# The order of batch 0's first transfers and of the late weight loads in an attention and mixture-of-experts block

## What was changed

SyncE's queue writes batch 0's shift row as zeros early, and rewrites it later only if the bound fails. The 13 late weight loads move from ahead of `stack_ones(0)` and q's copies to behind the near copies. Of k's near copies, ScalarE's queue issues parts 0 and 1 ahead of its modulation copies, and SyncE's queue issues part 2. The write of the modulation rows to DRAM moves ahead of the far copies. GpSimd doubles batch 0's values before it makes the gates, VectorE writes the values before it looks at the bound, and for later batches VectorE's last step of the bound waits for the broadcast as well.

```diff
@@ sync
             load_x(1)
             sp.dma_start(cst[:, P:C_N], consts[:, P:C_N]).then_inc(s["rest_in"], 16)
+            def stack_ones(i):
+                sp.wait_ge(stack_zeroed[i], 2)
+                sp.wait_ge(s["zeroed"], 4)
+                sp.dma_start(shift_rows(k_aug[i]), ones[:, :]).then_inc(ones_in[i], 16)
+
+            stack_ones(0)
+            sp.dma_start(shift_rows(q_aug[0]), shift[0][:, :]).then_inc(sh_in[0], 16)
+            for i in range(PARTS):
+                first_q(i)
+            sp.wait_ge(s["k_split"], PART_STEPS[2])
+            hold(sp)
+            first_terms(sp, k_aug, K_PART, k_parts, 2, NEAR, near_in)
             sp.wait_ge(s["ws_cleared"], 1)
             (13 late loads: wo in 8 pieces, bo, ws, bs, b1, b2)
-            (def stack_ones)
-            stack_ones(0)
-            for i in range(PARTS):
-                first_q(i)
+            sp.wait_ge(s["gate_rows"], 5)
+            sp.dma_start(mod_dram[0, :].rearrange("(b c d) -> b c d", b=B, d=D), mod_rows).then_inc(s["rows_out"], 16)
             for i in range(PARTS):
                 first_terms(sp, q_aug, Q_PART, q_parts, i, FAR, qk_in[0])
-            sp.wait_ge(s["gate_rows"], 5)
-            sp.dma_start(mod_dram[0, :].rearrange("(b c d) -> b c d", b=B, d=D), mod_rows).then_inc(s["rows_out"], 16)
             for i in range(PARTS):
                 sp.wait_ge(s["k_split"], PART_STEPS[i])
                 hold(sp)
                 first_terms(sp, k_aug, K_PART, k_parts, i, FAR, qk_in[0])
+            sp.wait_ge(s["flag_ready"], 1)
+            hold(sp)
+            large = sp.value_load(flag[0:1, 0:1], min_val=0, max_val=1)
+            with sp.If(large > 0):
+                sp.wait_ge(s["mx_read"], MX + 2)
+                hold(sp)
+                sp.dma_start(shift_rows(q_aug[0]), shift[0][:, :]).then_inc(near_in, 16)
             (then, unchanged, body(0): stack_ones(1), the broadcast mod_b, next_x(2), stack_qk(1), ...)
@@ scalar
             first_terms(act, k_aug, K_PART, k_parts, 0, NEAR, near_in)
+            act.wait_ge(s["k_split"], PART_STEPS[1])
+            hold(act)
+            first_terms(act, k_aug, K_PART, k_parts, 1, NEAR, near_in)
             act.wait_ge(s["mod_t_done"], 2)
...
-            for i in range(1, PARTS):
-                act.wait_ge(s["k_split"], PART_STEPS[i])
-                hold(act)
-                first_terms(act, k_aug, K_PART, k_parts, i, NEAR, near_in)
-            act.wait_ge(s["mx_read"], MX + 2)
-            act.dma_start(shift_rows(q_aug[0]), shift[0][:, :]).then_inc(sh_in[0], 16)
@@ gpsimd
+            values(b0)
             gates = mod_rows[:, 0:4:3, :]
             pool.wait_ge(s["mod_read"], 1)
...
-            values(b0)
             value_ones(1)
@@ vector, bound(b)
                 if b.at_least(1):
                     dve.wait_ge(s["mx_written"], MX * b.n)
+                    dve.wait_ge(s["mods_in"], 16)
                 nc.vector.reduce_max(flag[:, :], over_t[0:1, :], AX).then_inc(s["flag_ready"], 1)
@@ vector, row_maxima(b)
+                if first(b):
+                    dve.wait_ge(sh_in[0], 16)
@@ vector, batch 0
             bound(b0)
+            v_out(b0)
             row_maxima(b0)
-            v_out(b0)
             ln1_apply(Batch(1))
@@ tensor, row_maxima(b), where the bound fails
                     pe.wait_ge(s["mx_read"], base_ + MX + 2)
+                    if first(b):
+                        pe.wait_ge(near_in, 32 * TERMS + 16)
```

## The computation

```python
ga = (2 * (ga >= 0) - 1) * jnp.maximum(jnp.abs(ga), 0.25)
h = _layernorm(x) * (1 + ca) + sa
# attention, per head
scores = jnp.einsum('bhqd,bhkd->bhqk', Q, K) / jnp.sqrt(dk)
probs = jax.nn.softmax(scores, axis=-1)
intervened = probs.at[:, :, :, 0].set(0.0)
intervened = intervened / jnp.clip(intervened.sum(-1, keepdims=True), 1e-09, None)
combined = probs + 0.5 * (intervened - probs)
x = x + ga * (combined @ V @ Wo.T + bo)
# experts: each takes its top N/E rows by route_prob
h = _layernorm(x) * (1 + cb) + sb
x = x + gb * ffn(h)
```

## The kernel as it stood

| | |
|---|---|
| time, median of 3 runs | 437.2 us (436.55 to 443.17) |
| profiled execution | 436.43 us, span 434.3 us |
| PE busy | 338.5 us (78%) |
| ACT busy | 300.8 us (69%) |
| DVE busy | 261.3 us (60%) |
| POOL busy | 190.4 us (44%) |
| the 256 exponentials (L549, ACT) | 238.4 us busy, 1083 ns each; 6.9 us idle before them, 5.9 of it for the scores |
| broadcast mod_b, issue to landing | 2048 KB, 8.8 us |

### One profiled run, no edit

One profiled execution on the slowest core, in us unless ns is written; L12 is line 12 of the kernel. 1 busy time (PEld: TensorE's weight loads), 2 busy tenths in 40 slices (PEclk: granted clock), 3 DMA queues, 4 the chain that ended last, 5 costly groups with the idle time before them and its releaser, 6 DMA issues.

```text
span 434.3 us, 8494 instructions
## 1 busy us (share of the span) xinstructions
PE 338.5 (78%) x2959; PEld 121.6 (28%) x2959; DVE 261.3 (60%) x832; ACT 300.8 (69%) x395; POOL 190.4 (44%) x194
## 2 busy tenths in 40 slices
PE   2599899999999999999999994322159997288820
PEld 1222223222222222232222221111146543133410
DVE  5727767787878778777876256777865653221100
ACT  5389999999999999999999992467014443033300
POOL 6636432433336145234332041000074888888664
PEclk9979999999999999999999997555559999598985
DMA  4343715043052161250430102400023555355322
GB/s 136 94 141 127 196 34 140 27 134 89 27 168 82 41 181 29 78 144 6 127 95 3 51 26 66 128 29 0 0 76 95 141 118 105 61 102 105 37 24 24
DMA packets 41072, 35.67 MB, mean 82 GB/s; under 512 B 4636, under 2 KB 38716, under 8 KB 40900
## 3 DMA queue, kind: packets, MB, share of 16 engines
q1 hardware_dynamic: 33666, 27.98, 22.8%
q0 software_dynamic: 6144, 6.43, 8.9%
q10 hardware_dynamic: 1218, 0.68, 0.6%
HBM read 13.79 MB, written 8.54 MB: 51 GB/s over the span
## 4 chain that ended last, share of the span: by engine, by line
PE 47%; POOL 16%; issue 11%; ACT 9%; DVE 7%; DMA 6%; SPq 2%; POOLq 1%; ACTq 0%; DVEq 0%
PE acc L1557 23%; PE acc L1543 12%; POOL out L822 9%; PE acc L1439 6%; ACT probs L549 5%; POOL qk_aug L808 4%; ACT qk_aug L572 3%; DMA out<-qk_aug,idx_out 2%; PE acc L1444 2%; DMA qk_aug<-k_part 2%; SPq L377 1%; PE acc L1739 1%; DVE pv_sb L982 1%; DMA qk_aug<-h_rows,idx_in 1%; DMA x_in_sb<-in_x 1%
## 5 line engine op out<-in xcount | busy, mean ns | idle before, releaser
L549 ACT ACTIVATE probs<-acc 128x1024 f32<-128x1024 f32 x256 | 238.4, 1083 | 6.9 <-PE acc L1543 5.9
L1557 PE MATMUL acc<-probs,v_aug 128*32 128x512 f32 x1024 | 136.7, 606 | 1.7 <-ACT probs L549 0.8
L1543 PE MATMUL acc<-qk_aug 64*128 64x512 bf16 x512 | 81.8, 387 | 7.5 <-DMA qk_aug<-k_part 6.5
L822 POOL DMA_INDIRECT out<-qk_aug,idx_out x32 | 52.0, 1624 | 14.4 <-issue 9.1
L808 POOL DMA_INDIRECT qk_aug<-h_rows,idx_in x32 | 33.2, 1036 | 57.0 <-issue 52.5
L982 DVE STREAM_TRANSPOSE pv_sb<-acc 128x512 f32<-128x512 f32 x32 | 22.9, 717 | 28.6 <-PE acc L1557 28.6
L1543 PEld LDWEIGHTS acc<-qk_aug 64*128 64x128 bf16 x512 | 17.3, 94 | 76.4 <-ACT probs L549 55.8
L1557 PEld LDWEIGHTS acc<-probs,v_aug 128*32 128x32 f32 x1024 | 20.2, 108 | 51.9 <-issue 28.8
L687 POOL CAST q_part<-qf 128x512 bf16<-128x512 f32 x7 | 4.3, 610 | 58.3 <-DVE qf L890 58.3
L1747 PE MATMUL acc<-probs,qk_aug 128*128 128x512 f32 x56 | 29.4, 674 | 0.0
L589 ACT ACTIVATE probs<-acc,b_sb 128x512 f32<-128x512 f32 x28 | 19.3, 688 | 13.5 <-PE acc L1726 13.2
(11 more groups left out here) (204 smaller groups left out, 508.6 us busy)
## 6 DMA issues: line engine op xcount, KB each, us to landing
qk_aug<-q_part SPq DMA_DIRECT2D x42, 128.0 KB, 2.4
qk_aug<-k_part SPq DMA_DIRECT2D x42, 128.0 KB, 2.7
h_rows<-h2e SPq DMA_DIRECT2D x8, 528.0 KB, 3.0
qk_aug<-in_w SPq DMA_DIRECT2D x16, 256.0 KB, 3.5
x_in_sb<-in_x SPq DMA_DIRECT2D x8, 256.0 KB, 2.8
mod_b<-mod_rows SPq DMA_DIRECT2D x1, 2048.0 KB, 8.8
out<-x SPq DMA_DIRECT2D x8, 256.0 KB, 2.5
qk_aug<-q_part SPq DMA_DIRECT2D x12, 64.0 KB, 2.1
```

What stands on the lines that cost most here:

```text
L549: nc.scalar.activation(probs[u % 4][:, 2 * half:2 * half + 2, :], pairs[(2 * g + half) % PAIRS], ACT.Exp).then_inc(s["exp_done"], 1)
L822: nc.gpsimd.indirect_dma_start(out[:, :], bass.IndirectOffsetOnAxis(ap=idx_out[q][:, c:c + 1], axis=0), y_sc[q][:, c, :], None, compute_op ...
L1543: ins = mm(pairs[pair % PAIRS][:, side, :], side_rows(k_aug[b.par], side, hp, slice(kt * P, (kt + 1) * P)), side_rows(q_aug[b.par], side, ...
L1557: ins = mm(pv_bank[32 * j:32 * j + VC, :], v_aug[b.par][:, kt, SIDES * head_pair(hg, j // SIDES) + j % SIDES, :], probs[u % 4][:, j, :], s ...
```

## On the chip

The kernel now needs 1.6% more time.

The changed kernel takes 445.26 us (median of 4 runs, 443.14 to 445.64) against 438.14 us for the kernel before in the same comparison: a ratio of 1.0163, 95% interval 1.0123 to 1.0204. It is slower, by 1.6%; the interval leaves open whether by more than 2%. One of the four runs of the kernel before, 443.17 us, was a slow one; the ratio is that of the fast runs, and the median of the other three is 437.2 us. The traced execution took 445.64 us, its span is 443.8 us. That of the kernel before took 436.43 us, so the 9.2 us between the two traces are somewhat more than the difference of the medians.

A forecast was written before the change was run, and what follows sets the result against it. The prediction took the exponentials to bound the attention, with batch 1's start delayed about 7.3 us by the late broadcast and slower issues perhaps adding a microsecond: 437.2 + 7.8 = 445.0 us, 8 times in 10 between 441.0 and 448.5.

The forecast's parts named there:

- The queue's order: SyncE's queue: 13 late loads issue until 26.1, far copies until 34.2, so the broadcast starts about 7.3 us later.
- The way to the other side: Rival: loads issue fast, broadcast runs shorter, residual there by 42 as before; some 435.5 us; no chance of its own given.
- The gain at the start: Batch 0: k's last near copy lands near 20.7 instead of 22.6, about 2 us gained.
- Batch 1's start: Batch 1 hangs on broadcast, gabo, residual and copies; it starts about 7.3 us later, near 60.3 instead of 52.91.
- slower issues: After batch 1's start: slower issues may add a microsecond to the 7.3 us that stay.
- run back to back: Exponentials after batch 1's start: they follow without idle time, so the 7.3 us stay.
- stall of unit 8 for the far copies: Batch 0: unit 8 waits for far copies landing near 37; no size of its own, ends in batch 1's wait.
- VectorE's new wait for the broadcast: VectorE's added wait for the broadcast; no size given, ends in the wait for batch 1.
- The total: Whole kernel: 437.2 + 7.8 = 445.0 us; slower by over 2% 0.40, within 2% 0.56.

## Looking back

### Why the prediction was right, and where its steps missed

**The main cause.** The 13 late weight loads occupy SyncE's queue from 18.20 to 25.86 us. Their data is first needed by gabo, which started at 38.27 us in the kernel before; the copies and the broadcast behind them are needed sooner. Putting the loads behind these, with the rest of the change kept, took the ratio to the kernel before from 1.0163 to 1.0037; in the kernel before, moving the loads behind q's near copies and nothing else gave 1.0079. The loss has two causes that run side by side, each large by itself: with the far copies and the write of the modulation rows ahead of the loads, so that only the broadcast was late, the ratio was 1.0157, and with batch 1's copies put ahead of the load of batch 2, so that they no longer waited for the broadcast and only the late far copies were left, 1.0097. Counted from the run with the loads last, that is 1.2% and 0.6%, together more than the 1.26% of the whole change (each of these with an uncertainty of some 0.4%; the two were measured on another chip than the run with the loads last, each against the kernel before on its own chip). That fits two delays that hold up the same exponentials at the same time.

**The queue's order.** The prediction counted the issues on SyncE's queue one after another and put the broadcast 7.3 us later. It came at 36.71 instead of 29.41, 7.3 us later. This step was right to a tenth; the far copies, forecast to land near 37, let GpSimd go on at 36.15. The way to the other side, that the loads would issue so fast and the broadcast run so much shorter that the residual is there by 42, held in half: the broadcast was 2.1 us shorter, but the loads took 7.7 us to issue as against 7.8 before, and SyncE's queue had the residual only at 47.3. On issuing from several engines the Trainium skill says (DMA: Bandwidth & Descriptors, section "Issuing engines are not separate DMA queues") that it "will only save the time on the sequencer it takes to initiate the DMA, which is usually small relative to the DMA itself". Here the measurement decides: the 13 small loads took 0.41 to 0.71 us each to issue, against a median of 2.0 to 2.2 us from issue to landing for copies of 64 KB on the same queue, and what stood behind the loads waited for all 7.7 us of it.

**The gain at the start.** About 2 us were forecast; batch 0's first scores came 2.65 us sooner, at 20.01 instead of 22.66. As forecast, nothing of it is left at batch 1.

**Batch 1's start.** Forecast near 60.3 us, measured 59.51 (52.91 before). Two terms were mis-sized and partly cancelled. The broadcast was taken at its old 8.8 us from issue to landing; it took 6.7 us, so gabo came only 5.2 us later (43.47 for 38.27). The far copies just ahead of it in the kernel before do not explain the 8.8: with only the loads moved in that kernel, the same six copies stood as close ahead, and the broadcast took 7.1. Then batch 1's copies of q took 5.06 us to issue instead of 3.91, and k's were issued 6.8 us later than before; the forecast had allowed half a microsecond for slower issues. Why q's issued more slowly is not settled.

**The restart.** The prediction let the exponentials run back to back from batch 1's first scores on; its sum left out what a stop of TensorE costs after it ends. TensorE had waited 2.31 us for these scores. In the window from 60 to 62 us its granted clock was 0.50, the level of 1.2 GHz, and the eight weighing products at 60.05 took 1.93 us where the same eight take 1.07 at the full clock. So the lasting run of batch 1's exponentials began 8.02 us later, though its first scores came only 6.60 us later: 1.4 us for the restart. In the trace with the loads last it was more: first scores 1.5 us later than before, and the end of the attention 4.35 us later, after a stretch of 4 us at 0.50; but that is one trace, and its kernel is only 0.4% slower than the kernel before. The Trainium skill (TensorE: Matmul & The Clock Gate, section "HAM oscillation — how this bites in real kernels") describes a kernel whose TensorE falls to half rate while it waits for a transfer and starts the next work at that rate. These traces agree: the granted clock was 0.50 after waits of 2.31 and 7.04 us in the changed kernel, and 1.00 after the wait of 1.29 us in the kernel before.

**The stop in batch 0.** The prediction named a stall of unit 8 for the far copies and gave it no time of its own, since it was to end in the wait for batch 1. It was far from small, and it was not unit 8: TensorE stood for 7.04 us before the weighing of the fifth unit, and the exponentials for 7.50 us, the largest idle piece in the changed kernel. The far copies hold q's parts, GpSimd's split of batch 1's q waits for these buffers, VectorE's square of q waits for GpSimd, the emptying of the value bank stands behind it in VectorE's order, and TensorE waits for the bank. The forecast that this stop ends in the wait for batch 1 nearly held: behind it only 1.12 us of idle time were left at batch 1's first exponential. But to let the broadcast alone set the loss misses half of the picture: with batch 1's copies freed from the broadcast, the loss fell only from 1.63% to 0.97%.

**VectorE's new wait for the broadcast.** The prediction listed it among the things that end in the wait for batch 1. In the changed kernel it cost nothing, because VectorE reached it at 48.1, after the broadcast; it did bind, for 2.54 us, where only the broadcast was late and batch 0 had no stop to hold VectorE back.

**The total.** 445.0 us were forecast and 445.26 measured. Against the 437.2 us before, 7.8 us were forecast; the measured ratio makes it 7.1 us, and the attention of the two traces differs by 8.0. That the sum comes out so close is partly luck: batch 1's first scores came 6.6 us later, where 7.3 were forecast, and the restart, which the sum left out, added 1.4. What the traces show behind the attention (1.5 us more) lies within the spread of the other traces and is not explained. Open is also why the run with the loads last still is 0.4% over the kernel before (interval 0.03 to 0.72%): the wait of gabo, which counts all 13 loads though it uses only one of them, and the restart at the low clock point to it, but were not tried apart.

### What to carry to other kernels

A transfer that is needed late is not free to issue early or in between: on one queue each issue took about half a microsecond here, and the ones behind it wait. Before issues are reordered, list what stands behind the moved ones and what each of those releases, also through buffers that come free (far copies, then q's parts, then the value bank), and place the late loads behind the last of them. A sooner start of a stage gains nothing while the next stage hangs on another chain, and where the gain turns into a longer wait of TensorE, the restart at the lower clock can cost more than was gained.

### What the runs showed of the hardware that was not expected

A broadcast of 2 MB took between 6.7 and 9.2 us from issue to landing, and its neighbours in the queue explain only part of that. It took 6.7 to 7.3 us in the three traces in which the queue issued only the small write of the ones in the 1.8 us ahead of it and nothing for 10 us behind it, 8.9 us with twelve copies of 128 KB right behind it, and 9.2 us with twelve of 64 KB behind it. But with the 13 small loads behind it, it took only 7.1 us; and with six copies of 64 KB close ahead of it, it took 8.8 us in the kernel before and 7.1 us in that kernel with the loads moved. The cause of this difference stays open. The twelve copies of 64 KB landed late themselves, so that GpSimd, which waited for them, went on 3.4 us after the last issue instead of 1.6 us.

A wait of TensorE also cost time after it had ended: at a granted clock of 0.50 the same eight weighing products took 1.93 us instead of 1.07. The next exponentials stood idle for 1.32 us behind them, where the kernel before shows 0.21 us at that place, though they are the longer work at the full clock.
